# Narrow attentions: the maxima's transposes and rows one place earlier, one product fewer, statistics and mask between the maxima

### What is the reference?

```python
x = x + _L1_xattn_ref(_layernorm(x), ctx_1024, ctx_1024, w_proj, b_proj)
...
def _L1_xattn_ref(x, cond_k, cond_v, w_proj, b_proj):   # no projection of q, k, v
    q = x.reshape(B, T, H, d) * scale
    k = cond_k.reshape(B, S, H, d) * scale
    v = cond_v.reshape(B, S, H, d)
    w = softmax(einsum('bthd,bshd->bhts', q, k), axis=-1)
    return einsum('bhts,bshd->bthd', w, v).reshape(B, T, W) @ w_proj.T + b_proj
```

### Which lines change?

In all three attentions TensorE's transposes of the maxima of batch b + 1 go ahead of the last part of the second scores of batch b, and ScalarE copies their rows ahead of the last exponential of batch b. In layer 1 the product of the queries with the identity and the copy ahead of it are left out: the queries are taken from the transposes in `psF`. In layers 1 and 3 the first step of a later pair's normalisation (the statistics) goes between the second and third maximum of an even batch; in layer 2 the mask of the next pair goes there.

```diff
--- before.py
+++ after.py
@@ -153,12 +153,17 @@
 LN_STEPS = 3
 
 
-def layernorm_vector(pr, dve, steps, i, w, x4, xn):
+def layernorm_stats(pr, w, x4):
+    for c in range(TPI):
+        ins = pr.nc.vector.bn_stats(w["stats"][:, c, :], x4[:, c, :])
+    return ins
+
+
+def layernorm_vector(pr, dve, steps, i, w, x4, xn, stats_made=False):
 
     nc = pr.nc
-    for c in range(TPI):
-        ins = nc.vector.bn_stats(w["stats"][:, c, :], x4[:, c, :])
-    steps.done(ins)
+    if not stats_made:
+        steps.done(layernorm_stats(pr, w, x4))
 
     st, mv = w["stats"], w["mv"]
     nc.vector.tensor_tensor(mv[:, 0, :], st[:, :, 1], st[:, :, 4], ALU.add)
@@ -612,6 +617,7 @@
 
     nc, s = pr.nc, pr.sig
     masked = layer == 2
+    plain = layer == 1
     dv = P // H
     T4 = TPI * P
     with ExitStack() as ctx:
@@ -711,11 +717,16 @@
                     .then_inc(s("k_high").sem, 1)
 
             def front_x(j):
+                if plain:
+                    return
                 act.wait_ge(s("ln_T").sem, s("ln_T").at(j + 1))
                 nc.scalar.activation(xT[:], psF[:], ACT.Copy).then_inc(s("xT_ready").sem, 1)
 
             def front_q(j):
-                act.wait_ge(s("q_proj").sem, s("q_proj").at(j + 1))
+                if plain:
+                    act.wait_ge(s("ln_T").sem, s("ln_T").at(j + 1))
+                else:
+                    act.wait_ge(s("q_proj").sem, s("q_proj").at(j + 1))
                 if j >= 2:
                     for half in range(2):
                         wait_stacked(act, j - 1 if j > 2 else 0, half)
@@ -791,9 +802,9 @@
                 if p and j + 2 < ITERS:
                     front_q(j + 2)
                 exp(b, 2)
-                exp(b, 3)
                 if b + 1 < B:
                     max_rows(b + 1)
+                exp(b, 3)
                 if not p and j + 1 < ITERS:
                     front_k(j + 1, range(3, 4))
                 if p and j + 1 < ITERS:
@@ -955,9 +968,9 @@
                     scores(b + 1, 3)
                 if b:
                     heads_out(b - 1, 1)
-                scores_T(b, 3)
                 if more:
                     max_T(b + 1)
+                scores_T(b, 3)
                 if not p and j + 2 < ITERS:
                     front_q(j + 2)
                 if p and j + 1 < ITERS:
@@ -977,9 +990,15 @@
 
         @block.vector
         def _(dve):
-            def front_ln(j):
+            def front_stats(j):
+                layernorm_stats(pr, w, tile4(x_sb, j)).then_inc(s("dve_steps").sem, 1)
+
+            def front_ln(j, stats_made=False):
                 steps = Steps(dve, s("dve_steps"), j, LN_STEPS)
-                layernorm_vector(pr, dve, steps, j, w, tile4(x_sb, j), xn)
+                if stats_made:
+                    steps.k = 1
+                    dve.wait_ge(s("dve_steps").sem, s("dve_steps").at(j * LN_STEPS + 1))
+                layernorm_vector(pr, dve, steps, j, w, tile4(x_sb, j), xn, stats_made)
                 steps.end()
 
             def front_mask(j):
@@ -1056,7 +1075,14 @@
                 if b >= 2:
                     add(b - 2)
                 if b + 1 < B:
-                    for h in range(4):
+                    for h in range(2):
+                        largest(b + 1, h)
+                if masked and not p and j + 1 < ITERS:
+                    front_mask(j + 1)
+                elif not p and j + 3 < ITERS:
+                    front_stats(j + 3)
+                if b + 1 < B:
+                    for h in range(2, 4):
                         largest(b + 1, h)
                 if p and j + 2 < ITERS:
                     front_q(j + 2)
@@ -1068,11 +1094,9 @@
                 if b:
                     normalise(b - 1)
                 if not p and j + 3 < ITERS:
-                    front_ln(j + 3)
+                    front_ln(j + 3, stats_made=not masked)
                 if p and j + 3 < ITERS:
                     front_xn(j + 3)
-                if masked and not p and j + 1 < ITERS:
-                    front_mask(j + 1)
             add(B - 2)
             if layer == 3:
                 f3_variances(pr, dve, Steps(dve, s("dve_steps"), ITERS, LN_STEPS), ahead.tensors, 0)
@@ -1084,6 +1108,8 @@
                   bias_added=n1, ln_T=n1, xT_ready=n1, q_proj=n1, q_ready=n1, q_split=n1, v_proj=n1, v_ready=n1, k_spread=n1,
                   k_ready=4 * n1, scores=4 * B, maxed=4 * B, max_T=B, max_ready=2 * B, scores_T=4 * B, probs=4 * B, heads_out=B,
                   sums_inverted=B, heads_norm=B, attn_proj=B, x_added=B, dve_steps=n1 * LN_STEPS)
+    if plain:
+        counts.update(xT_ready=0, q_proj=0)
     if masked:
         counts.update(mask_ready=n1, wraw=32 * n1)
     if layer == 3:
```

### What does the profiler show before the change?

How to read it: one execution, slowest core, us unless ns; L and a number is a source line. 1 busy time by engine, 2 the same in 40 slices (tenths; PEclk the granted TensorE clock), 3 DMA queues, 4 the chain that set the end, 5 groups by cost and what they waited for, 6 DMA issues and landing times. The chain is left out here.

```text
span 1677.4 us, 24265 instructions
## 1 busy us (share of the span) xinstructions
PE 1487.3 (89%) x8213; PEld 1045.6 (62%) x8213; DVE 1201.1 (72%) x2586; ACT 884.8 (53%) x1622; POOL 179.3 (11%) x172
## 2 busy tenths in 40 slices
PE   6999989899699999988979999999999989979307
PEld 5777775666466666566647877666766656645107
DVE  3889876697577767557756576867686568877895
ACT  2756644787366666466642333333333237857893
POOL 3111011112000000021410000000000011130000
PEclk9999999999699999999999999999999999989758
DMA  5000000421112211152202333543244411200001
GB/s 179 1 1 1 0 1 4 117 58 39 57 57 82 89 57 57 67 171 57 59 16 102 126 143 109 202 167 140 112 187 176 151 50 47 55 20 0 0 0 51
DMA packets 37901, 126.20 MB, mean 75 GB/s; under 512 B 10269, under 2 KB 13597, under 8 KB 26782
## 3 DMA queue, kind: packets, MB, share of 16 engines
q1 hardware_dynamic: 37790, 124.78, 21.6%
HBM read 103.38 MB, written 2.49 MB: 63 GB/s over the span
## 5 line engine op out<-in xcount | busy, mean ns | idle before, releaser
L1017 DVE TENSOR_REDUCE mP_a<-psY_a 128x8 f32<-128x512 f32 x192 | 125.5, 686 | 71.8 <-PE psY_a L843 71.6
L761 ACT ACTIVATE probs_a<-psX_a 128x512 f32<-128x512 f32 x192 | 112.8, 596 | 98.0 <-PE psX_a L870 96.3
L1838 ACT ACTIVATE xsh_f<-xs_f 128x512 fp32r<-128x512 f32 x128 | 79.9, 631 | 159.6 <-DVE xs_f L2083 159.5
L1595 DVE SCALAR_TENSOR_TENSOR g_f<-psU_f,cols_f1w,t_f 128x512 f32<-128x512 f32 (+1 forms) x104 | 78.0, 750 | 61.8 <-ACT t_f L1411 60.0
L1949 PE MATMUL psX_f<-xs_f,wo_f2w 128*128 128x512 f32 x256 | 119.6, 598 | 2.1 <-DVE xs_f L2083 1.5
L870 PE MATMUL psX_a<-xs_a,ks_a 128*128 128x256 f32 x384 | 95.6, 331 | 10.1 <-ACT xs_a L750 10.1
L1411 ACT ACTIVATE t_f<-psU_f,cols_f1w 128x512 f32<-128x512 f32 (+1 forms) x104 | 71.2, 685 | 54.0 <-PE psU_f L1481 53.4
L1496 PE MATMUL psO_f<-h_f,w_f1w 128*128 128x512 f32 x192 | 98.4, 595 | 0.4 <-DVE h_f L1607 0.4
L1024 DVE RECIPROCAL heads_a<-psV_a 128x256 f32<-128x256 f32 x48 | 84.2, 1753 | 17.9 <-PE psV_a L883 17.8
L843 PE MATMUL psY_a<-ks_a,xs_a 96*128 96x256 f32 x384 | 90.8, 337 | 4.2 <-DMA xs_a<-ql_a 2.7
L2087 DVE TENSOR_TENSOR xsl_f<-xs_f,xsh_f 128x512 fp32r<-128x512 f32 x128 | 87.8, 686 | 7.7 <-ACT xsh_f L1838 6.3
(11 more groups left out here) (439 smaller groups left out, 3948.1 us busy)
## 6 DMA issues: line engine op xcount, KB each, us to landing
spread_f<-f_routes SPq DMA_DIRECT2D x16, 1024.0 KB, 5.7
wq_f2w<-f_routes SPq DMA_DIRECT2D x16, 1024.0 KB, 4.7
wk_f2w<-f_routes SPq DMA_DIRECT2D x16, 1024.0 KB, 4.7
wv_f2w<-f_routes SPq DMA_DIRECT2D x16, 1024.0 KB, 4.7
ring_f2w<-f_routes SPq DMA_DIRECT2D x16, 1024.0 KB, 4.6
xs_a<-qh_a SPq DMA_DIRECT2D x168, 64.0 KB, 2.0
xs_a<-ql_a SPq DMA_DIRECT2D x84, 64.0 KB, 2.0
xs_a<-probs_a SPq DMA_DIRECT2D x36, 64.0 KB, 2.0
```

What stands on the lines that cost most here:

```text
L761: nc.scalar.activation(probs[:, b % 2, g, :, :], psX[g % 2][:].rearrange("p (e t) -> p e t", e=2), ACT.Exp, scale=float(dv) ** -0.5).then_ ...
L1017: nc.vector.tensor_reduce(mP[:, b % 2, h // 2, col:col + 8], psY[h % 2][:].rearrange("p (h k) -> p h k", h=8), axis=AX.X, op=ALU.max).then ...
L1595: nc.vector.scalar_tensor_tensor(g_[r, g % 2, :], psU[g % 2][r, 0, :], cols[r, k:k + 1], t3[r, g % 2, :], ALU.add, ALU.mult).then_inc(s("h ...
L1838: nc.scalar.activation(xsh[:, e % RING, :], xs[:, e % RING, :], ACT.Copy).then_inc(s("x_high").sem, 1)
```

### How long did it take before?

| | before |
|---|---|
| median of 3 runs | 1678.5 us (1675.51, 1678.5, 1680.8) |
| profiled execution | 1679.44 us, span 1677.4 us |
| TensorE (PE) busy over the span | 1487.3 us, 89% |
| VectorE (DVE), ScalarE (ACT) busy over the span | 1201.1 us, 884.8 us |
| layer 1, 310 to 430 us | PE 106.98, DVE 94.23, ACT 86.15 us busy, granted PE clock 0.96 |
| layer 2, 745 to 873 us | PE 114.37, DVE 92.12, ACT 78.70 us busy, granted PE clock 1.00 |
| layer 3, 1390 to 1505 us | PE 102.43, DVE 94.02, ACT 79.07 us busy, granted PE clock 0.95 |

### What was predicted before the run?

TensorE was taken to bound the narrow attentions; gains of 8 us (first), 10 us (second) and 2 us (third) summed to 20 us, 1.2%. Expected was 1659 us, between 1651 and 1669.

### What happened to the run time?

Run time went down by 0.71%.

The changed kernel takes 1667.1 us (median of four runs, 1665.9 to 1668.09) against 1677.83 us for the kernel before, a ratio of 0.9929 with a 95% interval of 0.9908 to 0.9950. It is 10.7 us faster; the prediction was 19.5 us.

What follows compares the result with a forecast made beforehand.

Steps and rivals of the forecast that it cites:

- the first attention: Layer 1: six even batches give 4.2 us, two without a product about 0.5 us each, the prologue about 3: 8 us.
- TensorE bounds the loop, so what it loses is gained: Narrow attentions: TensorE bounds them (107.0 of 120 us busy in 310 to 430 us), so time is gained where it loses work or waits.
- The third attention: Layer 3: gain from row waits alone, six at 0.22 us and two larger, about 2 us; moved statistics counted as nothing.
- The prologue of the first attention: Start of layer 1: its chain loses two products and two copies, about 3 us.
- The mask: Layer 2: its 0.43 us fit VectorE's 1.64 us gap, ending TensorE's 1.37 us wait; seven batches give 8 to 9.6 us.
- The way to slower: Transposes awaiting all four maxima and the later last exponential hold TensorE about 0.6 us in 45 batches: 27 us, 1685 us; slower 0.03.

### Why was the prediction right in direction and too large?

The kernel got faster by 10.7 us where 19.5 were forecast; 1667.1 us lies near the upper end of the range of 1651 to 1669. The main cause of the gain is the mask's place in the second attention together with the earlier rows: that attention got 6.45 us shorter, and the mask moved alone gave 4.4 us. The main cause of the missing half is that in the first attention the work taken from TensorE turned into waits: 8 us were forecast and 2.85 came. A step below is the time from VectorE's reciprocal for one batch to that for the next; the prologue is what stands ahead of the first one.

- **"TensorE bounds the loop, so what it loses is gained" was the step that failed.** In the first attention 0.7 us per even batch was forecast from leaving out the identity product (1.02 us) and from the earlier rows of maxima. The rows did come 0.69 us earlier against the reciprocal (1.03 us behind it before, 0.34 after), but the step did not follow. TensorE was 97.2 of 108.25 us busy from the first reciprocal to the end of that attention, but it already met VectorE's normalisation, the reciprocal of the softmax sums and a multiplication, on time: these ended at 361.26 and the projection, which reads the heads they make, began at 361.32. From the reciprocal to the projection is 2.27 us before, 2.27 us after and 2.28 us with the product put back. With 1.02 us less to do, TensorE waits 0.44 us for the rows and 0.78 us for the heads. The third attention, which kept its product, shows it too: its steady steps fell from 7.20 and 7.21 to 7.11 and 7.03 us, exactly as in the first. With the product put back alone the kernel took 1668.56 us, 1.5 us more, and kept those steps.
- **The normalisation is one of several chains of like length.** With the reciprocal replaced by a 0.42 us multiplication, so that the heads are not divided by their sums, the time was 1644.57 us, and 1643.42 us with the product in it: it still showed no cost. TensorE then waited 0.47 us behind ScalarE's fourth key copy, which comes 2.28 us after the rows begin. With that copy moved as well, 1641.69 us and, with the product, 1640.68 us, it waited 0.54 us for the DMA that stacks queries. What would have to be shortened before the product counts was not found; that the DMA is the last such chain was not tried.
- **The prologue of the first attention** was forecast at 3 us for two products and two copies; it got 1.58 us shorter, some 0.4 us of it perhaps clock, and is 1.06 us longer with the product put back.
- **The mask was right in kind, the count was off.** It was to fit into a gap of VectorE's and take a wait from TensorE in seven batches. TensorE's wait of 1.37 us is gone and the steps that held it fall from 9.76 to 8.17 us, by more than the 1.1 to 1.4 us forecast. But seven batches were counted (which makes 7.7 to 9.8 us at that price, where 8 to 9.6 stood), while TensorE's waits for the mask in the kernel before are five, four of 1.37 us and one of 0.22: the last two masks have no layer normalisation of a later pair ahead of them in VectorE's list, and in the first of the seven batches TensorE shows no wait for the mask. And the last mask's step got 1.26 us longer, as it was held under a GpSimd operation. Moved alone, the mask gave 4.4 us; the attention as a whole got 6.45 us shorter, for a forecast of 10.
- **The third attention** was forecast at 2 us from waits for the rows. These waits were larger, 5.0 us in nine before and 0.9 us in two after, yet the steps gave only 1.15 us, as TensorE's waits for the heads rose from 5.9 to 11.7 us: the step that failed in the first attention failed here as well. The rest of the 3.70 us between the two traces is mostly TensorE's clock in the prologue, so that it was luck that these traces show more than the 2 us forecast.
- **The way to slower did not come about in the steady batches.** It was that the transposes, which now wait for all four maxima earlier, and the later last exponential hold TensorE by 0.6 us in each batch. In the steady batches the transposes' row has no wait, if only just: in the batch shown the maxima end at 356.32 and the transposes begin at 356.41. TensorE waited ahead of them at the last mask (1.46 us) and at the start of the attentions, where such waits rose from 3.1 us in five to 6.3 us in six.

### What carries over to other kernels?

An engine that is 90% busy need not be the one that sets the period. Before pricing removed work, follow from that engine each result that it hands away and gets back in the same period, and add the time of that loop: a consumer that starts within 0.1 us of its operand leaves no room, though its own row lists no wait (here only its weight load did, 0.31 us). When an operation is moved into a gap of its engine, look in every repetition for what the other engines do in that gap, not in one.

### What did the hardware show unexpectedly?

VectorE's mask conversion (int32 to bf16, both in SBUF) takes 0.42 us, but 2.64 to 3.40 us when it started under a GpSimd subtraction of 128x2048 elements, as the last mask did in all eight kernels with the mask moved, and each time it ended 0.28 to 0.29 us after that operation did. The mask before it started under a GpSimd conversion of the same size and took 0.96 to 2.04 us, again until 0.28 us after it. The maxima read from PSUM ran under the subtraction at their usual 1.29 us for two. The Trainium skill, SBUF — State Buffer, section "Who interferes with whom", says that GpSimd and VectorE's two-port modes contend for one pair of ports, where "Whoever issues first gets the shared pair for the whole instruction", and that a reduction never contends on trn2; the traces agree with both, by these numbers, though they do not name the mode in which the mask conversion ran.

The reciprocal of 128x256 values takes 1.76 us, four times the multiplication with a constant in its place (0.42 us).
